# Taking seven groups of identity products out of the tail of a transformer block

## The diff under test

All seven `k` stages after the end of attention leave TensorE's list; the four in the head stay, as do the identity products written out ahead of the list. The other engines' lists, and TensorE's order of all other stages, are the same.

```diff
-WARM_STAGES, WARM_PRODUCTS, HEAD_WARM = 11, 4, 4
+WARM_STAGES, WARM_PRODUCTS, HEAD_WARM = 4, 4, 4
...
-        "urdssvvgussvvxssvvvsshrphguvvvssgudhssvvhgssvvussvguvvxvdhhgugukkpdkhhgugudhkhxdguguhchgkugukkhh"
-        "ddhhd"),
+        "urdssvvgussvvxssvvvsshrphguvvvssgudhssvvhgssvvussvguvvxvdhhgugupdhhgugudhhxdguguhchguguhhddhhd"),
```

## The computation

```python
h = _layernorm(x) * (1 + ca) + sa
x = x + ga * attn(h)                       # 16 heads, causal, softmax, w_proj
h = _layernorm(x) * (1 + cb) + sb
# fp4(v): per block of 16, scale = max|v| / 6, v / scale to the nearest of the grid, times scale
gate = fp4(h) @ fp4(w_gate).T              # 256 -> 704
up   = fp4(h) @ fp4(w_up).T
x = x + gb * (fp4(silu(gate) * up) @ fp4(w_down).T)    # 704 -> 256
```

## The kernel as it stood

| | us |
|---|---|
| time, median of 3 (lowest to highest) | 356.5 (356.18 to 360.05) |
| the profiled execution: its time | 355.5 |
| the profiled execution: span of the slowest core (all cores) | 353.8 (350.3 to 353.8) |
| TensorE busy | 331.1 (94%) |
| VectorE busy | 257.8 (73%) |
| ScalarE busy | 256.4 (72%) |
| GpSimd busy | 199.4 (56%) |
| identity products of `keep_warm`, 122 records, median of one | 0.275 |

### One profiled run, no edit

The page is one execution under the profiler, slowest core; times in us unless marked ns, Lnnn a source line. Parts: engine busy times, 40 slices in busy tenths (PEclk is TensorE's granted clock), DMA queues, the critical chain, the costliest instruction groups (busy, mean ns, idle before and its releaser), DMA issues. The chain is left out here.

```text
span 353.8 us, 8011 instructions; the slowest of 8 cores (350.3 to 353.8 us)
## 1 busy us (share of the span) xinstructions
PE 331.1 (94%) x2692; PEld 231.8 (66%) x2692; DVE 257.8 (73%) x530; ACT 256.4 (72%) x387; POOL 199.4 (56%) x326
## 2 busy tenths in 40 slices
PE   6997998799989999999999999999999999998893
PEld 6983543346445665666758776777776867997762
DVE  3825988778847594667739966897986898988570
ACT  9558999899997988876867878785758685343220
POOL 2032576333153618696798578768546857663620
PEclk9899999999999999999999999999999999999997
DMA  6988714326480130402713431002003000200002
GB/s 164 313 242 207 184 40 104 88 67 149 95 246 18 39 109 5 95 16 60 197 47 65 91 116 53 12 2 67 11 3 85 0 11 7 63 2 31 2 1 70
DMA packets 26177, 28.10 MB, mean 79 GB/s; under 512 B 8704, under 2 KB 17934, under 8 KB 26126
## 3 DMA queue, kind: packets, MB, share of 16 engines
q1 hardware_dynamic: 26126, 27.48, 30.0%
HBM read 10.30 MB, written 2.23 MB: 35 GB/s over the span
## 5 line engine op out<-in xcount | busy, mean ns | idle before, releaser
L1346 ACT ACTIVATE prob<-psS 128x1024 f32<-128x1024 f32 (+2 forms) x160 | 144.4, 947 | 19.2 <-PE psS L1909 15.4
L1158 POOL TENSOR_SCALAR_AFFINE_SELECT prob<-prob 128x128 f32<-128x128 f32 (+1 forms) x176 | 64.5, 395 | 43.4 <-ACT prob L1346 43.2
L1929 PE MATMUL psY<-prob,v_ones 128*17 128x256 f32 (+1 forms) x960 | 76.0, 425 | 2.5 <-POOL prob L1158 2.3
L1855 PE MATMUL psW<-wgu,xqT 128*128 128x352 f32 x384 | 70.5, 331 | 1.0 <-DVE dn_gated L1693 0.5
L1909 PE MATMUL psS<-qst,kst 64*128 64x256 f32 (+1 forms) x480 | 62.0, 352 | 5.7 <-ACT prob L1346 4.0
L1855 PEld LDWEIGHTS psW<-wgu,xqT 128*128 128x128 f32 x384 | 60.8, 188 | 6.6 <-issue 3.5
L1909 PEld LDWEIGHTS psS<-qst,kst 64*128 64x128 f32 x480 | 35.7, 184 | 42.5 <-ACT prob L1346 21.5
L1929 PEld LDWEIGHTS psY<-prob,v_ones 128*17 128x17 f32 x960 | 20.5, 96 | 35.0 <-issue 14.5
L1224 POOL TENSOR_TENSOR arena<-arena,h_scales 128x64 f32<-128x64 f32 (+1 forms) x30 | 27.7, 923 | 2.4
L881 DVE SCALAR_TENSOR_TENSOR arena<-arena,by_blocks 128x704 f32<-128x704 f32 (+1 forms) x30 | 28.1, 936 | 1.0
L1855 PE MATMUL psW<-wdown,hqT 128*128 128x256 f32 x204 | 27.1, 286 | 0.1
(11 more groups left out here) (147 smaller groups left out, 512.3 us busy)
## 6 DMA issues: line engine op xcount, KB each, us to landing
kst<-parts_k SPq DMA_DIRECT2D x48, 128.0 KB, 2.8
qst<-parts_q SPq DMA_DIRECT2D x48, 128.0 KB, 2.6
x_res<-x SPq DMA_DIRECT2D x8, 256.0 KB, 3.2
out<-x_res SPq DMA_DIRECT2D x8, 256.0 KB, 2.2
x_norm<-x SPq DMA_DIRECT2D x3, 512.0 KB, 5.7
y_all<-y_raw SPq DMA_DIRECT2D x48, 32.0 KB, 2.0
y_all<-w_mod SPq DMA_DIRECT2D x1, 1024.0 KB, 13.0
rows<-mod_dram SPq DMA_DIRECT2D x4, 256.0 KB, 4.7
```

Source lines behind the costliest of these rows:

```text
L1158: ins = nc.gpsimd.affine_select(out=tile, in_=tile, compare_op=ALU.is_ge, fill=0.0, base=0, pattern=[[0, places], [1, P]], channel_multipl ...
L1346: nc.scalar.activation(weights(n, sg, g, kb, r), score_banks(n, sg, g, kb, r), ACT.Exp, scale=D ** -0.5).then_inc(exped, 1)
L1855: last = nc.tensor.matmul(out_ap, *((a, w) if weight_moves else (w, a)), start=(i == 0), stop=(i == len(todo) - 1))
L1929: last = nc.tensor.matmul(psY[j * M:j * M + D + 1, off:off + w], v_ones[:, kb, g * GH + j, :], weights(n, sg, g, kb, r)[:, t, i * w:(i + 1 ...
```

## Expected

No single engine was taken to bound the last 50 us, though TensorE alone bounds the final 11. The sum was 356.5 - 0.4 + 1.7 + 1.7 = 359.5 us; the prediction was 359.3 us, range 355.6 to 362.5.

## Measured

Slower: a run takes 0.76% more time than it did.

| | before | after |
|---|---|---|
| time, median of 20 runs (lowest to highest), us | 356.11 (355.12 to 362.52) | 359.04 (356.38 to 368.93) |
| ratio after / before, 95% interval | | 1.0076 (1.0056 to 1.0096) |
| profiled execution: its time, us | 355.5 | 359.73 |
| span of the slowest core (all cores), us | 353.8 (350.3 to 353.8) | 357.6 (350.8 to 357.6) |
| TensorE busy, us | 331.1 | 335.5 |

What follows compares the result with a forecast made beforehand.

Steps and rivals of the forecast that it cites:

- two falls of the clock: Behind the gaps ahead of 320.2 and 336.8 us: one fall to 1.2 GHz each, adding 1.7 + 1.7 us.
- the clock falls in the gaps that the groups had filled: Tail: TensorE idles some 3 to 4 us, then 2 to 3 us; the granted clock falls to 1.2 GHz.
- The size of one fall, 1.7 us: Read from the head of the profile: some 3.4 us at half speed lose 1.7 us of work.
- One fall behind each of the two gaps: First slows a down product and next tile's gate and up products; second slows closing transposes and down products; 1.7 us each.
- The idle time ahead of the input transposes: Ahead of 320.2 us: with the groups gone TensorE was to idle for some 3 to 4 us.
- The gain, put at 0.4 us: At the end: removing some 6.3 us of TensorE work, mostly in front of waits, was to save 0.4 us.
- TensorE bound the last 11 us by itself: Last 11 us: TensorE alone sets the pace with transposes, two down products, transposes and the last down product.

## Review

### Why the prediction was right, and where it was not

The prediction was 359.3 us, by two falls of the clock; measured were 359.04 us, ratio 1.0076. The direction and the size are right, the sum behind them only in part: that the two figures lie 0.3 us apart is partly luck.

**The main cause: the clock falls in the gaps that the groups had filled.** Right. The forecast was that TensorE's granted clock would fall to 1.2 GHz while TensorE waits ahead of the closing transposes, and that the products behind would then run slowly. After, it fell there on 7 of 8 cores. On those cores it was 26.2 us or more from the last input transposes to the last down product, on the one that kept its clock 24.72 us, against 24.74 us before. With the last pair of groups put back and the other five left out, no core fell there and the time was that of the kernel before (ratio 1.0006, 0.9988 to 1.0023), while all seven left out, measured again, gave 1.0064 (1.003 to 1.0099). On the slowest core the falls made this part and the one ahead of it 4.55 us longer, and 2.0 us came back at the end. The run with the pair put back was also the one that ruled out the other reading, that TensorE running ahead is what costs. With that pair alone left out the gap was 1.95 us, three of eight cores fell, and the time stayed the same (ratio 1.0005, 0.9988 to 1.0022). In the three profiles with a gap of 2.83 us or more 18 of 24 cores fell.

**The size of one fall, 1.7 us.** Right: a fall lasted 3.4 us, at half speed. A fall ahead of the closing transposes cost 1.4 to 1.7 us, one of twice the length (6.8 us) about 2.9 us.

**"One fall behind each of the two gaps", the other ahead of the last input transposes.** This step missed. There only 2 of 8 cores fell, in a second measurement 3; and there was a third gap, ahead of the gate products near 310 us with 2.06 us of idle time, where 4 and then 5 cores fell. A fall at that one costs 0 to 0.6 us, because TensorE waits for VectorE again behind it: the wait ahead of the input transposes shrinks from 2.20 to 1.22 or 0.63 us. No core that fell at the first of the three gaps fell at the second. The idle time ahead of the input transposes was forecast as 3 to 4 us and was 2.20: TensorE had already waited 2.06 us ahead of the gate products, and so reached this place later than was thought.

**The gain, put at 0.4 us.** Mis-sized, and in the wrong place. The prediction had TensorE bound the last 11 us by itself. TensorE's own part gained nothing: from the last input transposes to the last down product 24.72 us without a fall against 24.74. But the closing part, from the start of the last down product to the end, shrank from 8.85 to 6.82 us. Before, VectorE starts nothing for 3.30 us behind its branch on the flag and holds up the last two operations; that hid in the chain of waits under "issue". The group between the last gate and up products delayed VectorE's last tile, and the beginning of that branch by 0.6 us against the last down product. With this group alone taken out the mean span fell by 1.2 us (ratio 0.9978, 0.9956 to 1.0) with TensorE's part unchanged. Where the group stays, a TensorE that is late through a fall hides the branch too: with the last pair alone out the closing part was 7.6 us on cores that fell and 8.9 us on the others. With both the group and the last pair out the falls added 1.3 us ahead of the last down product and the closing part gave 1.4 us back (ratio 1.0021, 0.9993 to 1.0048), on cores with and without a fall alike. The branch accounts for 1.0 us of the 2.0 us that the closing part lost; the other 1.0 us lies behind VectorE's last operation (3.91 to 2.87 us), and its cause is not shown.

**What made up for it: the time is the slowest core's.** The prediction added two falls as if every core had them. They do not: in two profiled executions each core spent one to three times 3.4 us of the tail at the lower clock, and the slowest is always one with three: core 1 in the first (357.6 us, where core 6 with one took 350.8), cores 3 and 7 in the second (358.2 and 358.6). In the second measurement the mean span of the cores rose by 1.4 us and that of the slowest core by 2.3 us (2.7 us by the median). The falls are not the whole spread: core 1 of the first had also begun its tail 1.3 us later than the slowest core before, ahead of the first changed place; the tail then cost it 4.55 us by falls and gave 2.0 us back at the end. A missed gain of 1.5 to 2 us, a missed spread between the cores and this late beginning so came near to cancelling. That they did is luck.

What stays open: what ends the span behind VectorE's last operation (from the last store's issue to the end it is 2.6 to 2.9 us after, 3.1 to 4.7 us before), and why the tail begins late in both profiles of the change (1.1 us in the first). In the first, four cores were granted only 0.81 of the full clock for some 15 us of the head; in the second, six of eight cores had a fall of 3.4 us between 32 and 109 us, against one in the kernel before. In the second measurement this part may be the 0.7 us of the 1.4 us that the tail does not explain. No run shows whether it comes with the change or by chance.

### What to carry to other kernels

A product that nobody reads paid here where it stood in a wait of TensorE that was followed by TensorE-bound work, and cost where it delayed the work of another engine. One group or pair in each of three gaps, and none elsewhere, took 0.4% off the kernel with all seven groups (ratio 0.9961, 0.994 to 0.9982), most of it by leaving out the group between the last gate and up products (1.2 of the 1.4 us of the mean span). Before a term is put down as free, follow the chain through the other engines to the end of the span, branches included. Where some cores meet a loss and others do not, price it by the core that meets it most often, not by the mean.

### What the hardware showed that was not expected

- The same idle time ahead of the closing transposes did not mean the same clock. After 2.83 us or more the clock fell on 18 of 24 cores (three profiles), after 1.95 us on 3 of 8, after 1.05 to 1.60 us on 0 of 24.
- A fall of the clock in the tail lasted 3.4 us, or 6.8 us on four cores of these profiles. On core 1 after it went on for 6 us under products without a pause (from 339.77 us, clock back at 345.8).
- VectorE started nothing for 3.30 us behind the load of a flag and a branch that skips a block of its program, in a chain where its single operations take 0.4 to 0.9 us.
- Beside half and full clock the profiles show 0.81 of the full clock, on the four cores of one die, for some 15 us in the head of the first profile of the change.
